# Twelve-layer perceiver: two attention layers run as one stream over all batches, with half key loads, paired value products and changed first projections

## The diff under test

- `attend_context` runs once for each layer, over 64 heads; transposes and the product with `Wo` become steps inside the stream, placed in slots where bank 7 is free.
- Keys of a head are loaded in two halves, with a semaphore for each half.
- In each odd slot the value products of two earlier slots are taken together; four buffers of exponentials instead of three.
- New keys and values: one unit every 6 slots (before: every 8).
- The guard products of a head go 3, 2, 3, 2, 2, 2, 0 to its slots, and 2 to the slot before.
- In the first projections the stores stand 3 (with rotary tables 4) chunks behind the loads instead of 2, and the ones are set by GpSimd there and not in the layer norm.

```diff
-    if coming is None:
-        GUARDS, SHIFT_AT = (2, 3, 2, 3, 2, 2, 2, 0), 7
-    elif rope:
-        GUARDS, SHIFT_AT = (1, 3, 3, 3, 2, 2, 2, 0), 7
-    else:
-        GUARDS, SHIFT_AT = (3, 3, 2, 2, 3, 3, 0, 0), 6
...
+    PERIOD, PS, LAG = 6, 4, 2
+    VALUES_AT = (3, 10) if rope else (3, 9)
+    SUM_AT, FREE, NEW_END = 9, (2, 5, 8) if rope else (2, 5, 8, 11), H * PERIOD + 2
...
+    OUTPUT = {gap(EU * (head + 1) + 3): head for head in range(HEADS - 1)}
+    TURN = {gap(BU * (b + 1) + 6 + EU): b for b in range(B - 1)}
+    APPLY = {gap(BU * (b + 1) + 6 + (2 + t) * EU): (b, t) for b in range(B - 1) for t in range(QT)}
+    GUARDS = (3, 2, 3, 2, 2, 2, 0, 2)
...
+                for i in range(UNITS + LAG):
+                    head, e = i // EU, i % EU
+                    coming_guards = guards(i)
+                    if coming_guards and e != EU - 1:
+                        guard(*coming_guards[0])
+                    if i < UNITS:
+                        scores(i)
+                    for coming_guard in coming_guards[e != EU - 1:2 - (e == EU - 1)]:
+                        guard(*coming_guard)
+                    if i >= LAG and i % 2 == 1:
+                        weigh(i - LAG - 1)
+                        weigh(i - LAG)
+                    for coming_guard in coming_guards[2 - (e == EU - 1):]:
+                        guard(*coming_guard)
+                    new_keys(i)
+                    if i < UNITS and e == 6 and head + 1 < HEADS:
+                        shift(head + 1)
+                    if i in OUTPUT:
+                        output(OUTPUT[i])
+                    if i in TURN:
+                        turn(TURN[i])
+                    if i in APPLY:
+                        apply(*APPLY[i])
...
+def load_half(sp, keys, kstack, h, slot, half, landed):
+
+    columns = slice(half * S // 2, (half + 1) * S // 2)
+    for part, (first, count) in enumerate(K_RUNS):
+        src = keys[part, h * D:(h + 1) * D, columns].unsqueeze(0).to_broadcast([count, D, S // 2])
+        sp.dma_start(kstack[first * D:(first + count) * D, slot, columns], src).then_inc(landed, 16)
...
-                for c in range(C_ALL + 2):
+                for c in range(C_ALL + BEHIND):
...
-                       constants=[(kstack[SHIFT:ROWS, :, :], 1.0), (values[0][:, :, :, D:VW], 1.0),
-                                  (values[1][:, :, :, D:VW], 1.0)]
-                       + ([(eps[:, :], 1e-6)] if rope else []))
+                       constants=[(eps[:, :], 1e-6)] if rope else [])
+            ones = (kstack[SHIFT:ROWS, :, :], values[0][:, :, :, D:VW], values[1][:, :, :, D:VW])
```

More of the change, by code:

```diff
@@ L1174, in _ @@
                                  ).then_inc(w_in[i % WS], 16)
-                keys.all_stored(sp)
+                keys.all_stored(sp, 1)
             @block.gpsimd
@@ L2076, in part_columns, with project_first @@
     return dest[:, f * P:(f + 1) * P, c * KC:(c + 1) * KC].rearrange("s p n -> p s n")
-def project_first(core, wq, queries, scale, wk, wv, context, keys, v, first, kstack, ahead):
+def project_first(core, wq, queries, scale, wk, wv, context, keys, v, first, kstack, ones, ahead):
     nc, ps = core.nc, core.ps
@@ L2193, in _ @@
             def _(pool):
+                link = chain(pool, ones_done)
+                for place in ones:
+                    link(nc.gpsimd.memset(place, 1.0))
                 def low(i):
@@ L2201, in _, with project_rope @@
                     low(i)
-def project_rope(core, wq, queries, q_rope, scale, wk, wv, context, keys, v, k_rope, first, kstack):
+def project_rope(core, wq, queries, q_rope, scale, wk, wv, context, keys, v, k_rope, first, kstack, ones):
     nc, ps = core.nc, core.ps
@@ L2686, in attend_context @@
     EU = KT // 4
-    rope = coming is not None and coming["rope"] is not None
-    lead = 2 if rope else 1
+    BU, HEADS = H * EU, B * H
+    UNITS = HEADS * EU
+    rope = coming["rope"] is not None
     kind = RopeKeys if rope else NextKeys
-    if coming is None:
-        GUARDS, SHIFT_AT = (2, 3, 2, 3, 2, 2, 2, 0), 7
-    elif rope:
-        GUARDS, SHIFT_AT = (1, 3, 3, 3, 2, 2, 2, 0), 7
-    else:
-        GUARDS, SHIFT_AT = (3, 3, 2, 2, 3, 3, 0, 0), 6
-    V_AT = 5 if rope else 4
-    units_of = [range(sum(GUARDS[:e]), sum(GUARDS[:e + 1])) for e in range(EU)]
@@ L2700, in attend_context, with new_unit, both @@
-    OUT, SPARE = 6, 7
+    OUT, SPARE = 6, 7
+    PERIOD, PS, LAG = 6, 4, 2
+    VALUES_AT = (3, 10) if rope else (3, 9)
+    SUM_AT, FREE, NEW_END = 9, (2, 5, 8) if rope else (2, 5, 8, 11), H * PERIOD + 2
+    def new_unit(i, offsets):
+        b, r = i // BU, i % BU
+        for f in range(CT):
+            c, rest = divmod(r - offsets[f], CT * PERIOD)
+            if b < B - 1 and rest == 0 and 0 <= c < NK:
+                return CT * (NK * b + c) + f
+        return None
+    def both(offset):
+        return offset, offset + PERIOD
@@ new lines, in new_chunk, with gap @@
+    def new_chunk(i, offset):
+        u = new_unit(i, (offset, -1000))
+        return None if u is None else u // CT
+    def gap(i):
+        while i // BU < B - 1 and i % BU < NEW_END and i % BU % (CT * PERIOD) not in FREE:
+            i += 1
+        return i
+    OUTPUT = {gap(EU * (head + 1) + 3): head for head in range(HEADS - 1)}
+    TURN = {gap(BU * (b + 1) + 6 + EU): b for b in range(B - 1)}
+    APPLY = {gap(BU * (b + 1) + 6 + (2 + t) * EU): (b, t) for b in range(B - 1) for t in range(QT)}
@@ L2701, in attend_context, with guards @@
+    QUERY_AT = 2 * EU
+    GUARDS = (3, 2, 3, 2, 2, 2, 0, 2)
+    def guards(i):
+        e, ahead = i % EU, i // EU + 1 + (i % EU == EU - 1)
+        first = 0 if e == EU - 1 else GUARDS[-1] + sum(GUARDS[:e])
+        return [(ahead, first + k) for k in range(GUARDS[e]) if i < UNITS and ahead < HEADS]
     with ExitStack() as c:
         sb = core.allocator(c)
-        p = sb([P, 3, 4 * T])
+        p = sb([P, PS, 4 * T])
+        att, attT = core.xn, sb([P, CT, T])
         gm, neg = sb([P, 2, QT, NK]), sb([P, 2, QT])
@@ L2714, in _ @@
             @block.sync
             def _(sp):
[L2716 to L2745, removed]
+                new.load_chunk(sp, 0)
+                for head in (1, 2):
+                    load_half(sp, keys[0], kstack, head, head, 0, near_in[head])
+                    load_half(sp, keys[0], kstack, head, head, 1, far_in[head])
+                new.load_chunk(sp, 1)
+                for i in range(UNITS):
+                    head, e = i // EU, i % EU
+                    for half in range(2):
+                        if e == EU // 2 * (1 - half) and head + 3 - half < HEADS and head >= half:
+                            sp.wait_ge(qk, i)
+                            b, h = divmod(head + 3 - half, H)
+                            if h == 0 and half == 0:
+                                new.all_stored(sp, b)
+                            load_half(sp, keys[b], kstack, h, head % 3 if half == 0 else (head + 2) % 3, half,
+                                      (near_in, far_in)[half][(head + 3 - half) % 3])
+                    if i % BU == QUERY_AT and i // BU + 1 < B:
+                        b = i // BU + 1
+                        sp.dma_start(qstacks[b % 2][0:SHIFT], queries_of(b)).then_inc(queries_in, 16)
+                    chunk = new_chunk(i, LOAD_AT)
+                    if chunk is not None and chunk + 2 < new.chunks:
+                        new.load_chunk(sp, chunk + 2)
+                    if new_unit(i, STORE_AT) is not None:
+                        new.store(sp, new_unit(i, STORE_AT))
@@ new lines, in claim_spare, with guard @@
+                def claim_spare(*until):
+                    for sem, value in held:
+                        pe.wait_ge(sem, value)
+                    held[:] = until
+                def guard(head, g):
+                    t, kc, h, q = g // NK, g % NK, head % H, qstacks[head // H % 2]
+                    if g == 0 and head >= 1:
+                        pe.wait_ge(near_in[head % 3], 16 * KEY_DMAS * keys_loads(head))
+                        pe.wait_ge(shift_done, head)
+                    if g == NK // 2 and head >= 1:
+                        pe.wait_ge(far_in[head % 3], 16 * KEY_DMAS * keys_loads(head))
+                    if g == 0 and h == 0 and head >= 1:
+                        pe.wait_ge(queries_in, 16 * (head // H))
+                    if GU * head + g >= 2:
+                        pe.wait_ge(max_done, GU * head + g - 1)
+                    near = bias is not None and kc == 0
+                    mm = nc.tensor.matmul(ps[:, 4 + g % 2, :], q[0:SHIFT, h, t * P:(t + 1) * P],
+                                          kstack[0:SHIFT, head % 3, kc * KC:(kc + 1) * KC], start=True, stop=True,
+                                          skip_group_check=near)
+                    if near:
@@ L2803, in weigh, with output @@
                                               tile_position=(0, PART * j))
                     mm.then_inc(pv, 1)
```

(179 more changed lines are left out.)

320 lines of the change are left out of this document (101 added, 219 removed).

## The computation

```python
B, T, S, C, H, D = 4, 256, 4096, 256, 16, 16
q = layernorm(x) @ Wq * scale           # (B, T, C)
k, v = ctx @ Wk, ctx @ Wv               # (B, S, C)
# layer 0: q and k are RMS-normalised per head and turned by rotary tables
# layer 3: a relative-position bias is added to the scores
p = softmax(q_h @ k_h.T)                # for each batch and head: 256 x 4096
x = x + concat_h(p @ v_h) @ Wo
```

## The kernel as it stood

| what | value |
|---|---|
| median of 3 runs | 6808.01 us (6805.21 to 6847.6) |
| profiled execution | 6803.82 us, span 6801.9 us |
| mean granted TensorE clock | 0.921 |
| PE busy | 5643.6 us (83%) |
| VectorE busy | 3996.0 us (59%) |
| ScalarE busy | 3088.2 us (45%) |
| GpSimd busy | 1155.7 us (17%) |

### Profiler output for the unedited kernel

The page is one execution under the profiler, slowest core; times in us unless marked ns, Lnnn a source line. Parts: engine busy times, 40 slices in busy tenths (PEclk is TensorE's granted clock), DMA queues, the critical chain, the costliest instruction groups (busy, mean ns, idle before and its releaser), DMA issues. The chain is left out here.

```text
span 6801.9 us, 97601 instructions
## 1 busy us (share of the span) xinstructions
PE 5643.6 (83%) x33972; PEld 3134.5 (46%) x33972; DVE 3996.0 (59%) x8291; ACT 3088.2 (45%) x7696; POOL 1155.7 (17%) x1204
## 2 busy tenths in 40 slices
PE   5798999979578839999988899688887788787977
PEld 3344444333245524444434555333333366566844
DVE  5575666747631137676766233498898766553721
ACT  3465555530023305454544211498898933562111
POOL 4333332003243241010100000311110000001500
PEclk8899999988799969999998899899998799898998
DMA  4323232130178733232211111432232100323400
GB/s 120 95 82 92 80 98 72 54 129 0 49 247 258 257 100 87 78 91 80 85 46 37 33 36 35 132 93 89 79 99 63 43 28 7 61 55 133 144 15 26
DMA packets 323068, 579.69 MB, mean 85 GB/s; under 512 B 33182, under 2 KB 228644, under 8 KB 303764
## 3 DMA queue, kind: packets, MB, share of 16 engines
q1 hardware_dynamic: 304244, 523.36, 26.7%
q0 software_dynamic: 18336, 50.09, 2.0%
HBM read 441.46 MB, written 131.89 MB: 84 GB/s over the span
## 5 line engine op out<-in xcount | busy, mean ns | idle before, releaser
L2881 DVE TENSOR_REDUCE t<-banks 128x1 f32<-128x512 f32 x2048 | 1347.9, 688 | 362.8 <-PE banks L2760 297.6
L2989 ACT ACTIVATE t<-banks 128x1024 f32<-128x1024 f32 x1024 | 1049.6, 1025 | 702.2 <-PE banks L2788 548.9
L3220 ACT ACTIVATE t<-banks,t 128x256 f32<-128x256 f32 x2048 | 940.0, 532 | 74.5 <-DVE t L3157 51.9
L2760 PE MATMUL banks<-t 96*128 96x512 bf16 x2048 | 790.9, 394 | 135.7 <-PEq L67 79.8
L3157 DVE TENSOR_REDUCE t<-banks 128x4 f32<-128x1024 f32 x512 | 623.5, 1219 | 95.8 <-PE banks L3103 54.3
L2801 PE MATMUL banks<-t 128*17 128x256 f32 x8192 | 642.4, 385 | 16.4 <-ACT t L2957 13.5
L2788 PE MATMUL banks<-t 97*128 97x256 bf16 x4096 | 619.4, 273 | 0.0
L3220 ACT ACTIVATION_READ_ACCUMULATOR t<-banks,t 128x1 f32 x2048 | 506.5, 264 | 0.0
L2788 PEld LDWEIGHTS banks<-t 97*128 97x128 bf16 x4096 | 387.4, 98 | 221.3 <-issue 77.9
L2760 PEld LDWEIGHTS banks<-t 96*128 96x128 bf16 x2048 | 197.2, 97 | 624.6 <-DVE t L2881 419.7
L3116 PE MATMUL banks<-t 128*17 128x256 f32 x4096 | 326.9, 405 | 157.7 <-DVE t L3168 106.8
(11 more groups left out here) (440 smaller groups left out, 9076.1 us busy)
## 6 DMA issues: line engine op xcount, KB each, us to landing
t<-in_L_ffn_w SPq DMA_DIRECT2D x127, 640.0 KB, 5.7
t<-scratch_k SPq DMA_DIRECT2D x192, 384.0 KB
t<-scratch_k SPq DMA_DIRECT2D x192, 256.0 KB
scratch_k<-t SPq DMA_DIRECT2D x128, 384.0 KB, 15.5
xn_feat<-in_ctxT SPq DMA_DIRECT2D x80, 512.0 KB, 15.7
t<-in_ctxT SPq DMA_DIRECT2D x48, 512.0 KB
scratch_k<-t SPq DMA_DIRECT2D x192, 128.0 KB, 2.4
t<-scratch_k SPq DMA_DIRECT2D x192, 128.0 KB
```

The source lines that it names most:

```text
L2760: mm = nc.tensor.matmul(ps[:, 4 + g % 2, :], qstack[0:SHIFT, h, t * P:(t + 1) * P], kstack[0:SHIFT, slot(h), kc * KC:(kc + 1) * KC], start ...
L2881: nc.vector.tensor_reduce(gm[:, h % 2, g // NK, g % NK:g % NK + 1], ps[:, 4 + g % 2, :], AX.X, ALU.max).then_inc(max_done, 1)
L2989: nc.scalar.activation(p[:, i % 3, :].rearrange("p (b t) -> p b t", b=2), ps[:, 2 * (i % 2):2 * (i % 2) + 2, :], ACT.Exp).then_inc(exp_don ...
L3220: nc.scalar.activation(p[:, i % SL, j * T:(j + 1) * T], ps[:, 2 * (i % 3) + j // 2, (j % 2) * T:(j % 2 + 1) * T], ACT.Exp, bias=nm[:, i % ...
```

## Measured

The kernel now needs 0.84% more time.

The changed kernel takes 6879.16 us (median of 10 runs, 6875.62 to 6885.79) against 6808.58 us: ratio 1.0084, 95% interval 1.0061 to 1.0108. It is 71 us slower. The profiled execution has a span of 6875.6 us, a mean granted clock of 0.923 (before 0.921), TensorE busy 5626.0 us, VectorE 3943.1 us, ScalarE 3099.8 us.

The account below looks back on a forecast made before the run. TensorE was taken to set the pace in the two rewritten attention layers while a batch runs. The terms summed to 6808 - 100 - 20 - 20 = 6668 us, with a range of 6570 to 6760.

Parts of the forecast that it names:

- stops between batches taken away: First and fourth layers: one stream ends three stops each, 153 us; about 50 us of their work remains, leaving 100 us won.
- value products taken in pairs: Attention stream: saves about 0.19 us a pair, 97 us at most; third guard's wait for VectorE set against it, nothing won.
- ones out of the layer norms: Layer norms of three layers: memsets leave, where a 128x8 operation takes 7.04 us beside them; 20 us won.
- stores further behind the loads: Three first projections: loads issued ahead of stores win 20 us, an estimate and the least certain term.
- strongest way to the other side: Third guard product makes every pair of slots 0.5 us longer: 512 pairs, 256 us, kernel about 6920 us; slower given 0.08.
- this work moves into the slots at its old price: Output product and next batch's first projections: 8 to 10 us of TensorE a change in first layer, 7 in fourth.
- the denser packing, 98 of 128 slots: Stream's new keys are packed into 98 of 128 slots, so the rest falls back to VectorE's pace; pairing wins nothing.

## Review

### Why the prediction was wrong

6668 us were predicted, 140 us less than before; measured was 6879 us, 71 us more. By its terms:

| term | predicted | measured |
|---|---|---|
| stops between batches taken away (with the new deal of guards and the denser new keys) | -100 | -62: first layer -74, fourth +12 |
| value products taken in pairs | 0 | +121 |
| ones out of the layer norms | -20 | -11 |
| the next batch's first keys no longer ahead of the first exponential | 0 | -9 |
| stores further behind the loads | -20 | +40 |

They add to +79; the layers outside the attentions ran 4 us shorter, and the rest is within what one profiled run differs from another. The first row compares, from the first to the last exponential, the kernel with all of the change but the pairing with the kernel before: the first layer went from 1191 us (235 to 1426 us of the span) to 1117, the fourth from 1115 to 1127.

**The main cause: the pairing.** The kernel is slower because the value products of two slots are taken together in the odd slot. With that alone undone, value products in each slot and all else as changed, it took 6757.9 us: 121 us less than the changed kernel and 0.9912 of the one before. The prediction saw both sides, the cheaper pair (0.19 us a pair) and the third guard product that waits for VectorE, and set them equal: "I count this as nothing won". That step failed. The saving was there: a pair took 0.31 and 0.99 us where two single ones take 0.31 and 0.56 us each. But the single value products had stood between two guard products and covered a part of VectorE's 0.69 us maximum. Without them TensorE waited 0.30 and 0.99 us at the end of an even slot, then VectorE 1.48 us in the odd one, and a head of the fourth layer without new keys (a plain head) rose from 15.3 to 16.1 us. Over the whole kernel the guard products sat idle for 234.8 us, and for 126.6 us with the value products in each slot. The fourth layer lost more by the pairing (76 us, 1210.0 to 1285.6) than the first (48 us, 1325.6 to 1373.2): there VectorE also makes 0.95 us of bias additions between two maxima, and TensorE's longest wait in a plain head is 0.99 us, in most of the first layer's 0.40. The forecast's strongest way to the other side named this mechanism, with 256 us; its size was about half of that. With the pairing kept and only the third guard product moved behind the paired value products, the kernel took 6797.1 us, so pairing costs 82 us by the place of that guard and 39 us even so.

The value products go to four column tiles of 32, the guards use the full width. The Trainium skill, "TensorEngine Tiling (Array Packing)", section "Key Properties", says that changing the tiling mode drains TensorE. The trace agrees in sign: a guard is followed by value products after 0.31 us and by scores, of full width too, after 0.22; behind eight value products a guard starts after 0.56 us, and the row of maxima, which goes to a 32-column tile as well, after 0.46:

```profile
3563.97 0.63 PE L2801 MATMUL banks<-t 128*17 128x256 f32 x8
3564.43 0.60 PE L2774 MATMUL banks<-ident,t 128*1 128x128 f32 x4
```

**What the prediction did not have: the clock.** The granted clock fell to its lower level (1.2 of 2.4 GHz) 22 times in the fourth layer's stream: 12 times behind a pair of waits of 0.30 and 0.99 us, 10 times behind a wait of 1.38 us or more for VectorE in a head with new keys. A plain head with a drop took 17.7 instead of 16.1 us: about 22 x 1.6, or 35 us, an estimate. Moving the third guard product behind the paired value products took 20 of the 22 drops and 82 us away. The mean clock hid it, 0.923 after and 0.921 before, since the stops that were taken away had been partly at the lower level too (0.90 and 0.93 in 100 us that hold one).

**The second cause: the stores in the third attention.** The prediction counted later stores as 20 us won in the three first projections. They cost 51 us in layer 6 alone: it took 1188.5 us before, 1240.9 with the change, and 1189.5 with the stores two chunks behind again. The store of a chunk now stands in the queue behind a load that waits for the next chunk's products, and ScalarE can't write the next parts until that store has landed: a chunk took up to 16.85 us, against 7.5 with the stores two behind. Only in the first layer did the later stores win, 11 us (its projection also normalises and rotates the keys; which part of it gains is not shown). The prediction took the same sign for both without following what the store's buffer holds up.

**The stops.** That they would go was right, and in the first layer about the size (-74 us from the first to the last exponential with the pairing undone, against some 60 predicted). In the fourth layer nothing came of it: a unit of new keys and values cost 1.6 us in a batch of the kernel before and 3.1 us in the stream, 48 units, about 72 us. That is as much as the three stops had cost, where heads took 39.5, 39.8 and 38.5 us instead of 15.3. The prediction's step that failed here is that this work moves into the slots at its old price. Before, the units filled time in which TensorE would have been idle (1.0 us in a plain head, nothing in a head with a unit); in the stream 0.6 us of idle time is left even in heads with units. The prediction had named the denser packing, 98 of 128 slots, as the reason to expect nothing from the pairing; but spreading the units over 112 slots made the layer 13 us longer. Whether the deal of the guards, which the kernel before changed for batches with new keys, makes the difference is not tested.

**The memsets.** The prediction took 7 us off each of three layers; it came to 11 us in all. With the stores left two behind, the attention began 6.6 us earlier in the first layer (195.4 instead of 202.0 us behind the start of the layer norm) and 5.6 us earlier in the fourth (53.7 instead of 59.3), and layer 6 gained nothing. There the layer norm is 7.6 us shorter, but the memset of 12.45 us then holds the first low parts in the projection, and the gain is given back. The times to the first exponential fell by more, from 225.5 to 211.8 and from 81.1 to 73.2 us. The 9 us that are left belong to another step, as far as the traces show, which the prediction did not have: the first keys and values of the next batch are no longer projected ahead of the first exponential. The layer norm's 128x8 operation took 7.04 us beside the memset and 0.17 us without it. This agrees with the Trainium skill, "SBUF — State Buffer", section "SBUF: two separate sides", by which VectorE and GpSimd share a pair of ports as an exclusive lock.

### What to carry to other kernels

Work that looks like overhead between two dependent instructions of the busiest engine may be what hides the other engine's answer. Before small pieces are merged to save their switching cost, look at what stands on either side of each: here 0.2 us saved in every pair cost 121 us in 512 pairs. And a store moved behind later loads in one queue must be followed to its buffer: if the next write waits for its landing, the loads' waits become the store's.

### What was not expected of the hardware

A wait of 0.30 us and one of 0.99 us within 2 us, in a stream in which TensorE is otherwise busy, could be followed by a stretch at the lower clock: four score products took 1.06 us instead of 0.60, sixteen value products 1.91 us instead of 1.06. It did not happen each time: of 37 such waits of 0.99 us in the fourth layer 12 were followed by a drop, of 12 waits of 1.38 us nine. With the third guard product in the odd slots, where the waits are 0.30 and 0.55 us, no drop followed them, and only two of the same 12 waits of 1.38 us were followed by one. In the first layer, most of whose plain heads have no wait above 0.40 us, the clock fell once in the whole stream. So the waits alone do not tell when the clock falls; what else decides it is not shown.
